# Vision tower on one core: two token norms and the group norm's scaling move from ScalarE and GpSimd to VectorE, and about forty slots of the step schedule change

**Trace summary.** How to read it: one execution, slowest core, us unless ns; L and a number is a source line. 1 busy time by engine, 2 the same in 40 slices (tenths; PEclk the granted TensorE clock), 3 DMA queues, 4 the chain that set the end, 5 groups by cost and what they waited for, 6 DMA issues and landing times.

```text
span 6221.2 us, 128506 instructions
## 1 busy us (share of the span) xinstructions
PE 5651.2 (91%) x40295; PEld 3883.1 (62%) x40295; DVE 3995.6 (64%) x9338; ACT 3360.2 (54%) x6689; POOL 2722.6 (44%) x2600
## 2 busy tenths in 40 slices
PE   5879999999999989899998999989899999999985
PEld 3656666666656666566666656666566666666643
DVE  4456666666666666676666666666676666666653
ACT  2435555555555555555555555555555555555552
POOL 2534444444445535444443444435444453444412
PEclk7989999999999999999999999999999999999986
DMA  3222132232323223232232313223232232313112
GB/s 73 53 61 56 46 82 62 63 78 61 81 47 84 65 61 88 57 79 58 64 76 65 79 45 90 67 53 88 60 82 51 65 75 65 84 43 85 49 56 60
DMA packets 268206, 412.89 MB, mean 66 GB/s; under 512 B 41158, under 2 KB 198806, under 8 KB 257174
## 3 DMA queue, kind: packets, MB, share of 16 engines
q1 hardware_dynamic: 259222, 386.57, 26.6%
q0 software_dynamic: 8192, 16.79, 0.8%
HBM read 115.91 MB, written 78.12 MB: 31 GB/s over the span
## 4 chain that ended last, share of the span: by engine, by line
issue 41%; POOL 32%; PE 16%; DVE 5%; DMA 2%; ACT 2%; SPq 1%; POOLq 1%; DVEq 0%; ACTq 0%
POOL pr_lo L543 22%; PE bank L971 3%; POOL on L1383 2%; PE bank L999 2%; PE bank L1037 2%; POOL x_sort_d L1417 1%; DVE mxh L1794 1%; POOL mx L1425 1%; POOL rs L1347 1%; DMA stacks<-parts 1%; PE bank L1022 1%; PE bank L1015 1%; PE bank L877 1%; PE bank L997 1%; PE bank L794 1%
## 5 line engine op out<-in xcount | busy, mean ns | idle before, releaser
L1794 DVE TENSOR_REDUCE mxh<-bank 128x1 f32<-128x512 f32 x4096 | 2774.9, 687 | 1681.0 <-PE bank L971 1655.5
L1252 ACT ACTIVATE pr<-bank 128x512 f32<-128x512 f32 x4096 | 2411.1, 596 | 2070.9 <-PE bank L999 2019.0
L971 PE MATMUL bank<-stacks 128*128 128x512 f32 x4096 | 2047.0, 500 | 286.5 <-DVE mxh L1794 133.6
L543 POOL TENSOR_TENSOR pr_lo<-pr 128x1024 bf16<-128x1024 f32 x960 | 1825.6, 1904 | 741.1 <-ACT pr L1252 739.0
L999 PE MATMUL bank<-stacks 65*128 65x512 f32 (+1 forms) x4096 | 1657.1, 405 | 41.5 <-ACT pr L1252 35.8
L971 PEld LDWEIGHTS bank<-stacks 128*128 128x128 f32 x4096 | 788.4, 193 | 1019.3 <-DVE mxh L1794 735.9
L1383 POOL TENSOR_TENSOR on<-on,o_r 128x128 f32<-128x128 f32 x512 | 204.7, 401 | 1713.5 <-DVE on L1824 1712.5
L999 PEld LDWEIGHTS bank<-stacks 65*128 65x128 f32 (+1 forms) x4096 | 789.1, 193 | 208.2 <-ACT pr L1252 71.2
L997 PE MATMUL bank<-stacks 128*128 128x512 f32 x2048 | 827.1, 404 | 0.2 <-ACT pr L1252 0.2
L1022 PE MATMUL bank<-v,pr_lo 128*128 128x129 bf16 x8192 | 656.9, 221 | 35.4 <-POOL pr_lo L543 28.9
L1015 PE MATMUL bank<-v,pr 128*128 128x129 bf16 x8192 | 655.4, 223 | 0.8 <-ACT pr L1252 0.8
(11 more groups left out here) (194 smaller groups left out, 5541.5 us busy)
## 6 DMA issues: line engine op xcount, KB each, us to landing
stacks<-parts SPq DMA_DIRECT2D x384, 512.0 KB
stacks<-parts_d SPq DMA_DIRECT2D x224, 128.0 KB, 3.0
wring<-ew_d SPq DMA_DIRECT2D x384, 64.0 KB, 1.8
z<-x_sort_d SPq DMA_DIRECT2D x96, 256.0 KB, 3.7
y_sort_d<-z SPq DMA_DIRECT2D x96, 256.0 KB, 2.3
parts_d<-mx SPq DMA_DIRECT2D x16, 1024.0 KB, 4.5
stacks<-parts_d SPq DMA_DIRECT2D x224, 64.0 KB, 2.8
stage<-in_pe SPq DMA_DIRECT2D x16, 512.0 KB, 3.9
```

The source lines that it names most:

```text
L543: return eng.tensor_tensor(low_of(u, kt - 1).rearrange("p a b -> p (a b)"), w, hi, ALU.subtract)
L971: mm(maxb[k % 2][:, :], qs[:, t * P:(t + 1) * P], ks[:, g * HALF:(g + 1) * HALF], start=True, stop=True).then_inc(max_filled.sem, 1)
L1252: act.activation(pr[:, at % 2, kt, :], score[k % 2][:, :], ACT.Exp, scale=SCALES[layer]).then_inc(exp_done.sem, 1)
L1794: dve.tensor_reduce(mxh[:, layer, n // 2, n % 2:n % 2 + 1], maxb[k % 2][:, :], AX_X, ALU.max)\
```

**Old kernel.**

- time, median of 3 runs: 6226.23 us (6223.2 to 6230.03)
- profiled execution, its own time: 6223.2 us
- span of its profile: 6221.2 us
- TensorE matmul busy: 5651.2 us, 91%
- VectorE busy: 3995.6 us, 64%
- ScalarE busy: 3360.2 us, 54%
- GpSimd busy: 2722.6 us, 44%
- granted TensorE clock, mean: 0.966 of full speed

**Task.**

```python
h = x.reshape(16, 1024, 29) @ tok_W + pe
h = h + attn0(group_norm(layernorm(h)))      # 8 heads of 64; group_norm has scale and bias per channel
h = h + gelu(layernorm(h) @ tril(W1).T + b1) @ tril(W2).T + b2
h = h + attn1(layernorm(h))                  # 8 heads of 16
xf = layernorm(h)                            # the input of the experts
routes = argmax(xf @ switch_w.T + switch_b)  # one expert for each token, at most 1.2 * N / 16 tokens each
out = h + where(keep, expert(xf), xf) * route_prob
```

**Patch.** ScalarE's `norm_apply` is removed: norms 0 and 3 are applied by VectorE as norms 1 and 2 are, from the mean and the scale, and GpSimd no longer computes the bias `nm`. The scaling of `xnT` by the group norm moves from ScalarE to VectorE as well, right behind its coefficients, so that the semaphore `gn_coef` goes. In the slot tables of embedding and experts the two halves stand closer together or later; some projections and value chunks, which stood one step apart, stand two steps apart; `res0` moves ten steps forward, and `sum` and the store of the output eight steps. GpSimd's `residual0` and VectorE's `late` wait for less, and VectorE computes the last low part of a leading unit ahead of that step's maxima.

```diff
@@ -149,13 +149,13 @@
                 for c in range(1, 4) for n, (w, g) in enumerate(PROJECTS)}
-    return {f"{w}{c}.{g}": (41, 43, 51, 53, 116, 117, 124, 125)[4 * (c - 2) + n]
+    return {f"{w}{c}.{g}": (41, 43, 51, 53, 116, 118, 124, 126)[4 * (c - 2) + n]
             for c in range(2, 4) for n, (w, g) in enumerate(PROJECTS)}
 
 
 def value_slots(kind):
 
-    at = {"first": (14, 15, 46, 47, 78, 79), "final": ()}.get(kind, (26, 28, 53, 56, 132, 133))
+    at = {"first": (14, 15, 46, 47, 78, 79), "final": ()}.get(kind, (26, 28, 54, 56, 132, 134))
     return {f"v0c{1 + n // 2}.{n % 2}": step for n, step in enumerate(at)}
@@ -175,7 +175,7 @@
     slots = {f"{name}.{g}": LAST[kind] + step for g, half in enumerate(halves) for name, step in half.items()}
-    return {"copy": LAST[kind] - 46, "res0": LAST[kind] - 3, **slots}
+    return {"copy": LAST[kind] - 46, "res0": LAST[kind] - 13, **slots}
 
@@ -190,8 +190,8 @@
         return {}
-    at = {"xT0": 179, "xT1": 180, "h0": 182, "h1": 188, "ln.0": 183, "ln.1": 189, "z.0": 186, "z.1": 192, "zT0.0": 190, "zT0.1": 194, "gn": 195,
-          "gn_mean": 197, "gn_var": 200, "xn": 204, "q0.0": 207, "q0.1": 208, "k0.0": 209, "k0.1": 211, "v0c0.0": 213,
+    at = {"xT0": 179, "xT1": 180, "h0": 182, "h1": 184, "ln.0": 184, "ln.1": 186, "z.0": 188, "z.1": 190, "zT0.0": 191, "zT0.1": 193, "gn": 194,
+          "gn_mean": 196, "gn_var": 199, "xn": 203, "q0.0": 206, "q0.1": 207, "k0.0": 209, "k0.1": 211, "v0c0.0": 213,
           "v0c0.1": 215, "q1.0": 237, "q1.1": 239, "k1.0": 252, "k1.1": 254}
@@ -205,19 +205,19 @@
         at = {"oT1.0": 1, "oT1.1": 2, "attn1.0": 5, "attn1.1": 6, "ln.0": 7, "ln.1": 8, "z.0": 9, "z.1": 10, "zT3.0": 11, "zT3.1": 13,
-              "logits": 15, "route": 16, "rank": 21, "tables": 23, "prefix": 24, "place": 28, "wT0": 33, "wT1": 34, "eb0": 36, "eb1": 37,
+              "logits": 15, "route": 16, "rank": 21, "tables": 23, "place": 28, "wT0": 33, "wT1": 34, "eb0": 36, "eb1": 37,
               "scatter": 35}
         group, period, sums = 48, 10, (112, 122)
     else:
-        at = {"oT1.0": 18, "oT1.1": 19, "attn1.0": 20, "attn1.1": 23, "ln.0": 21, "ln.1": 25, "z.0": 25, "z.1": 29, "zT3.0": 28, "zT3.1": 31,
-              "logits": 34, "route": 36, "rank": 40, "tables": 42, "prefix": 43, "place": 48, "wT0": 59, "wT1": 60, "eb0": 62, "eb1": 63, "scatter": 65}
-        group, period, sums = 80, 12, (160, 178)
+        at = {"oT1.0": 18, "oT1.1": 19, "attn1.0": 21, "attn1.1": 22, "ln.0": 22, "ln.1": 24, "z.0": 26, "z.1": 28, "zT3.0": 30, "zT3.1": 31,
+              "logits": 36, "route": 38, "rank": 44, "tables": 46, "place": 54, "wT0": 59, "wT1": 60, "eb0": 62, "eb1": 63, "scatter": 65}
+        group, period, sums = 80, 12, (160, 170)
     at.update({f"{name}{g}": group + period * g + step for g in range(GROUPS)
                for name, step in (("load", 6 - period if g else -4), ("slots", 3), ("product", 5), ("weights", 7), ("store", 7))})
     return {**at, "gather": sums[0], "sum": sums[1]}
 
 
-NO_BANK = ("route", "tables", "prefix", "place", "scatter", "gather", "sum",
+NO_BANK = ("route", "tables", "place", "scatter", "gather", "sum",
            *(f"{name}{g}" for name in ("load", "weights", "store") for g in range(6)), "copy", "res0", "gn", "xn", *(f"{name}.{g}" for name in ("ln", "z", "ln1", "z1", "ln2", "z2") for g in range(2)))
@@ -1136,25 +1134,13 @@
 
-            def norm_apply(b, n, tokens, g):
-                s, dst = int(n == 0), z0_s if n == 0 else z
-                act.wait_ge(rstd_ready[n].sem, rstd_ready[n].at(b, g + 1))
-                for t in range(4 * g, 4 * g + 4):
-                    ins = act.activation(dst[:, t, :], tokens[:, t, :], ACT.Identity, bias=nm[:, s, t:t + 1], scale=rs[:, s, t:t + 1])
-                ins.then_inc(z_ready[n].sem, 1)
-
             def embed(seg, pre, b, AT):
                 for g in range(2):
                     yield AT[f"xT{g}"]
                     move_T(seg, f"{pre}xT{g}", half(xT_s, g), FT)
                 for g in range(2):
-                    yield AT[f"z.{g}"]
-                    norm_apply(b, 0, stage, g)
                     yield AT[f"zT0.{g}"]
                     move_T(seg, f"{pre}zT0.{g}", half(xnT, g))
-                yield AT["xn"] + 1
-                act.wait_ge(gn_coef.sem, gn_coef.at(b, 1))
-                act.activation(xnT[:, :], xnT[:, :], ACT.Identity, bias=gsm[:, 7:8], scale=gsm[:, 6:7]).then_inc(xn_ready.sem, 1)
                 for w, g in PROJECTS:
@@ -1219,8 +1205,6 @@
                 for g in range(2):
-                    yield AT[f"z.{g}"]
-                    norm_apply(b, 3, hm, g)
                     yield AT[f"zT3.{g}"]
@@ -1344,12 +1328,7 @@
                 link(seg, pool.tensor_tensor(dst, var, eps, ALU.add))
-                last = pool.tensor_tensor(dst, dst, pool_c[:, 0, 0:width], ALU.pow)
-                if n in (0, 3):
-                    link(seg, last)
-                    link(seg, pool.tensor_tensor(nm[:, s, ts], mv[:, s, ts, 0], dst, ALU.mult))
-                    last = pool.tensor_tensor(nm[:, s, ts], pool_c[:, 3, 0:4], nm[:, s, ts], ALU.subtract)
-                last.then_inc(rstd_ready[n].sem, 1)
+                pool.tensor_tensor(dst, dst, pool_c[:, 0, 0:width], ALU.pow).then_inc(rstd_ready[n].sem, 1)
 
@@ -1359,8 +1338,6 @@
                     await_drained(pool, seg, "attn0.0", "attn0.1")
-
-                    pool.wait_ge(z_ready[2].sem, z_ready[2].at(seg.l0, 2))
                 link(seg, pool.tensor_tensor(h0[:, :, :], stage[:, :, :], z0_s, ALU.add))
@@ -1402,7 +1379,7 @@
                     rstd(seg, b, 3, g=g)
-                yield AT["prefix"]
+                yield AT["place"] - 4
                 await_drained(pool, seg, f"{pre}rank")
@@ -1563,7 +1540,7 @@
             def norm_apply(b, n, tokens, g):
-                s, dst = int(n == 0), z
+                s, dst = int(n == 0), z0_s if n == 0 else z
                 dve.wait_ge(stats_ready[n].sem, stats_ready[n].at(b, g + 1))
@@ -1619,7 +1596,8 @@
                 link(seg, dve.tensor_tensor(gsm[:, 3:4], gsm[:, 2:3], gsm[:, 6:7], ALU.mult))
-                dve.tensor_tensor(gsm[:, 7:8], gnb_c, gsm[:, 3:4], ALU.subtract).then_inc(gn_coef.sem, 1)
+                link(seg, dve.tensor_tensor(gsm[:, 7:8], gnb_c, gsm[:, 3:4], ALU.subtract))
+                dve.tensor_scalar(xnT[:, :], xnT[:, :], gsm[:, 6:7], gsm[:, 7:8], ALU.mult, ALU.add).then_inc(xn_ready.sem, 1)
 
@@ -1630,6 +1608,9 @@
                     norm_stats(seg, 0, stage, g)
+                for g in range(2):
+                    yield AT[f"z.{g}"]
+                    norm_apply(b, 0, stage, g)
                 yield AT["gn"]
@@ -1685,7 +1666,7 @@
                     if (w, g) == ("q", 0):
-                        dve.wait_ge(res0_ready.sem, res0_ready.at(seg.l0 or seg.l1, 1))
+                        dve.wait_ge(res0_ready.sem, res0_ready.at(seg.l1, 1))
                     hi, lo, bias = (q1_hi, q1_lo, bq1_c) if w == "q" else (k1_hi, k1_lo, bk1_c)
@@ -1700,6 +1681,9 @@
                     norm_stats(seg, 3, hm, g)
+                for g in range(2):
+                    yield AT[f"z.{g}"]
+                    norm_apply(b, 3, hm, g)
 
@@ -1843,9 +1827,9 @@
                 for step, at, layer, u, kt in steps_of(seg.kind):
-                    tiles_due(seg, step)
                     if kt == 0 and at > 0 and units_of(seg.kind)[at - 1] in LEADING:
                         lo_parts(dve, seg, at - 1, T - 1).then_inc(lo_last.sem, 1)
+                    tiles_due(seg, step)
                     if at > 0 and kt in OUT_STEPS:
@@ -1892,12 +1876,12 @@
 OUT_STEPS = (4, 7)
-STORE_STEPS = {"loop": 184, "penult": 184, "final": 126}
+STORE_STEPS = {"loop": 176, "penult": 176, "final": 126}
 SCALES = (64 ** -0.5, 1.0 / math.sqrt(16))
 N_SMALL = 28
 PREP_DVE = 7
-DVE_LINKS = [18, 11, 40, 33, 58]
-POOL_LINKS = [20, 12, 18, 10, 12]
+DVE_LINKS = [20, 12, 41, 33, 58]
+POOL_LINKS = [12, 8, 10, 6, 4]
 
...
```

More of the change, by code:

```diff
@@ L364, in build @@
         ones = sb("ones", [P, P])
-        pool_c = sb("pool_c", [P, 4, T])
+        pool_c = sb("pool_c", [P, 3, T])
         tokw_sb = sb("tokw_sb", [FT, C])
@@ L408, in build @@
         rs = sb("rs", [P, 2, T])
-        nm = sb("nm", [P, 2, T])
         gst = sb("gst", [P, 2, 6])
@@ L471, in build @@
         gn_stat = Counts(sem("gn_stat"), 2)
-        gn_coef = Counts(sem("gn_coef"), 1)
         xn_ready = Counts(sem("xn_ready"), 1)
@@ L1328, in _ @@
         def _(pool):
-            for n, value in enumerate((-0.5, 1e-5, 1e-6, 0.0)):
+            for n, value in enumerate((-0.5, 1e-5, 1e-6)):
                 pool.memset(pool_c[:, n, :], value).then_inc(prep_pool, 1)
-            pool.wait_ge(prep_pool, 4)
+            pool.wait_ge(prep_pool, 3)
             def link(seg, ins):
```

**Forecast.** TensorE was taken to bound the kernel, so only its waits count: 20 us from wider slots plus 4 at start and end minus 6 at the maxima gives 18 us, so 6208 us, range 6165 to 6248.

**Effect.** The kernel now needs 6.0% more time.

The changed kernel took 6602.27 us, median of 4 runs (6585.3 to 6608.09), against 6225.52 us for the kernel before in the same comparison: a ratio of 1.060, with a 95% interval of 1.0579 to 1.0621. It is 377 us slower, far above the predicted range.

What follows compares the result with a forecast made beforehand.

Steps and rivals of the forecast that it cites:

- VectorE's 109 us more give back 6 us: At the maxima: 109 us of moved norms and scaling lie ahead of them on VectorE, in 1.4 us bursts, costing TensorE 6 us.
- Wider slots remove 20 us: At q projections and scaled xnT, where TensorE waited 23.2 and 6.0 us: wider slots remove some two thirds, 20 us.
- The start and the end: Where norms run alone: 4 us gained together, four applications taking 1.4 us on VectorE against 1.9 on ScalarE, two-step bias dropped.
- The strongest way to the other side: VectorE's norm waits for GpSimd's scale, maxima come late, a third of 109 us reaches TensorE: 6245 us; slower had chance 0.18.

**Why the prediction was wrong.**

The prediction was a small gain, 6208 us in a range of 6165 to 6248, and the kernel took 6602 us, against 6226 us before. The main cause is the new slots of the step schedule: they put VectorE's instructions beside long GpSimd instructions and before the data they need, the tiles of maxima queued behind them on VectorE came late to TensorE, and TensorE's gaps were followed by a lower clock. With all slots put back and the norms left on VectorE the kernel took 6309.69 us, 1.0116 times the kernel before, against 1.060 for the change; with the norms put back on ScalarE and the new slots kept it took 6571.65 us, 1.0534 times.

**"VectorE's 109 us more give back 6 us" was the step that failed.** This was the forecast that the work moved to VectorE would add 6 us to TensorE's wait for the maxima. It priced VectorE's additions at their duration in a quiet place, 346 ns each, and took the slack for granted. TensorE's wait for the maxima went from 133.6 us to 372.9 us. With the old slots, the moved work alone cost 73 us, and that wait rose by 25 us, to 158.3. The work itself was sized nearly right: the two norms and the scaling took 125 us of VectorE with the new slots (163 us with the old ones) against the 109. But VectorE's busy time rose by 250 us, since instructions that the change left on VectorE got longer, the applications of norms 1 and 2 and the two updates of `hm` by 139 us together. An instruction of VectorE that reads two tensors in SBUF, and the scaling of `xnT`, didn't take its own time but that of the GpSimd instruction beside it: norms 1 and 2, untouched, went from 346 ns at the mean to 576 ns, with single ones of norm 1 of 2.1 and 2.5 us, and all 114 applications and updates of over 0.53 us end 146 to 160 ns after a GpSimd tensor instruction. The Trainium skill, "SBUF — State Buffer", section "Who interferes with whom", states the rule: a VectorE instruction with two SBUF inputs contends with a GpSimd instruction that reads SBUF, for the shared pair of ports, and the one that comes second fully blocks. This trace agrees, with one addition: in 14 iterations an update of the sum that had begun under one low part (GpSimd's low half of the probabilities) ended only behind the next, and took 2.3 to 2.9 us. It also agrees on reductions, which that section counts as never contending on trn2: the 4096 reductions of maxima, which read PSUM, kept their 687 ns.

The kernel before showed it already, in a row that the prediction didn't look for: one product on VectorE took 1.85 us, where its shortest run is 0.28 us, beside a low part on GpSimd (start us, duration):

```profile
2687.66 1.89 POOL L543 TENSOR_TENSOR pr_lo<-pr 128x1024 bf16<-128x1024 f32 x1
2687.85 1.85 DVE L1754 TENSOR_TENSOR lg<-oh,prefix 128x128 f32<-128x128 f32 x1
```

**The slots were priced as spacing only.** The prediction put the slots down as a gain of 20 us from wider spacing and left out the moves of whole groups, which the diff shows. All slots together cost 4.8 of the 6.0 points (one point is one per cent of the time before, 62 us), and three moves make up most of that:

- The experts' front (from `attn1` to `place`), with the placing of the tokens moved from step 48 to step 54. There it reaches a unit of layer 0, in which GpSimd forms low parts of 1.89 us. The whole front put back alone gave 2.2 of the 6.0 points, 139 us; half of that came back in steps 36 to 84, which hold the placing. With it back, no update of `hm` by the placing took more than 0.41 us, against 1.43. The placing was not separated from the other entries of the front.
- The sum, from step 178 to step 170. GpSimd issues the last of the 8 gathers only at step 170 itself, so VectorE waited for it in every iteration, 65.0 us against 19.5 us in all, and then ran under two low parts. Put back alone, it gave 1.5 points, 95 us.
- `residual0`, from 3 to 13 steps before the end of a segment, onto norm 1 of the second half. Four applications took 5.07 us in place of 1.13. Put back alone, it gave 1.1 points, 67 us.
- The three together gave 4.1 points, 6348.96 us.

**"Wider slots remove 20 us" held at the q projections and had the wrong sign over all.** There TensorE's waits fell from 29.2 to 11.5 us, by 18 us. But they rose from 0.5 to 8.7 us at the k projections, from 3.1 to 17.9 us at the value chunks, and from 0.4 to 14.2 us at the transposes of the maxima (line 975), so in sum by 19 us. The waits view of TensorE in the kernel after (total us, times, longest):

```profile
PE bank L810 <- DVE v L1571: 17.0, 15, 1.1
...
PE bank L803 <- DVE parts L1559: 14.8, 30, 1.1
PE bank L975 <- DVE parts L1559: 14.2, 15, 1.0
```

Nearly all of the waits for `v` and, at line 975, for `parts` are new: one of each in every iteration, about 1 us long. Steps 108 to 150, where only the spacing changed, took 2.2 us longer in each iteration. They still took 2.6 us longer with the three groups above put back, and as long as before once all slots were back.

**The start and the end came out as summed.** They were to give 4 us, as norms that run alone are shorter on VectorE. The score matmuls of the kernel before and after (min, median, max ns, first and last start):

```profile
L999 PE MATMUL bank<-stacks x4096: 387/397/797, 95.5 to 6111.5; 65*128 65x512 f32 x98, 128*128 128x512 f32 x98
```

```profile
L997 PE MATMUL bank<-stacks x4096: 387/397/793, 92.4 to 6477.6; 65*128 65x512 f32 x98, 128*128 128x512 f32 x98
```

The first starts at 92.4 us against 95.5, and from the last to the end of the span it is 6585.3 - 6477.6 = 107.7 us against 6221.2 - 6111.5 = 109.7: 5 us gained. The reason given explains half of it. With the norms on VectorE and the old slots the same two stretches gave 1.5 and 1.2 us, and with the new slots and the norms on ScalarE 1.5 and 1.8 us.

**The strongest way to the other side named the right queue and the wrong reason.** It put the maxima late because VectorE waits for GpSimd's scale, and gave 6245 us. These waits are 10.3 us over all four norms, nowhere near the loss. And it left out the clock, which the prediction had not priced at all. The clock's mean fell from 0.966 to 0.934. At its two levels, 1.2 and 2.4 GHz, that is (1 - 0.966) x 2 x 6221 = 423 us at the lower before, and (1 - 0.934) x 2 x 6585 = 869 us after. Half of the additional 446 us, 223 us, is the most that this can cost, and the same matmuls took 198 us more. So to the 239 us more for which TensorE waited for late maxima came 198 us of slower matmuls, nearly one for one. That the gaps bring the lower clock is not shown by an experiment: it is read from their order, a gap of 1.60 or 3.11 us and then matmuls of 0.80 us, and from all eight kernels, in which the clock goes down from 0.966 to 0.934 as the wait for maxima goes up from 133.6 to 372.9 us, with two neighbouring pairs in the other order, by 0.001 and 0.004. No run held the gaps and changed the clock alone.

What stays open: how the 1.2 points of the norms on VectorE divide between their own time and their stretching (163 us of busy time, of which 102 are their own, 256 times 0.346 us and 16 times 0.812, if nothing runs beside them), and what part of the last 0.75 points of the slots is not the spacing's. Nor did any run keep a slot and take the GpSimd instruction beside it away, so how each group's loss divides between stretching, waiting for data and the clock is read from traces alone.

**What to carry to other kernels.**

In a kernel that orders its engines by hand, price a moved instruction at its new neighbours, not at its mean: for each VectorE instruction with two SBUF inputs, and for a `tensor_scalar` like this one, look at what GpSimd runs in that slot, and for each that ends a chain look at when its data land. Where the bounding engine waits on one queue in order, what stands ahead in that queue counts once the slack is gone, and here nearly as much again came in slower matmuls, since TensorE's clock was lower behind its gaps. Test the slots and the move of an engine as separate kernels; here the slots cost four times as much as the move.

**What the runs showed of the hardware.**

- VectorE's `scalar_tensor_tensor` on 128x128 float32 in SBUF takes 0.34 us alone, up to 2.50 us beside one GpSimd `tensor_tensor` and up to 2.93 us beside two in a row; it ended 146 to 160 ns behind the last of them each time. A column that is repeated along the row counts as such an input: the norm reads `stage`, `h` or `hm` and a column of `rs`. Where one of the inputs is in PSUM (`parts<-bank`), it stayed at 0.74 to 0.75 us.
- VectorE's scaling of 128x1024 in place took 812 ns in the two runs of it ahead of the pipeline, where GpSimd stood still, and 2392 to 2407 ns in the other 14, each time under a low part that had begun 36 to 51 ns earlier. With the slots as before it began 0.44 us behind the low part and took 811 or 812 ns all 16 times, less than the 1239 to 1252 ns of ScalarE. It has one SBUF tensor as input; the Trainium skill, "SBUF — State Buffer", section "Who interferes with whom", counts `tensor_scalar` among the instructions that can take both ports, and the trace agrees.
- GpSimd's own instructions stretched as well: `on<-on,o_r`, 401 ns at the mean before, averaged 459 ns in the changed kernel, with single ones of 1.3 us.
